# Cross-attention on eight cores: value matmuls in pairs of key tiles, and fewer, differently queued copies into the stacks

### What does this kernel compute?

```python
q = hidden_state @ Wq + bq
k = encoder_hidden_state @ Wk + bk
v = encoder_hidden_state @ Wv + bv
...
scores = jnp.einsum('bkgld,bksd->bkgls', q, k) * scale
scores = scores + encoder_attention_mask[:, :, None, :, :]
attn = jax.nn.softmax(scores, axis=-1)
out = jnp.einsum('bkgls,bksd->bkgld', attn, v)
out = out.transpose(0, 3, 1, 2, 4).reshape(b, l, H)
out = out @ Wo + bo
x = out + hidden_state
mu = jnp.mean(x, axis=-1, keepdims=True)
var = jnp.var(x, axis=-1, keepdims=True)
return (x - mu) * jax.lax.rsqrt(var + EPS) * gamma + beta
```

### What does the change do?

Copies into k_stack take two groups at once where both sit on the same partitions, so 24 issues become 15, and those of one stretch of q_stack (group 1) are issued by ScalarE's queue instead of SyncE's; a copy of the high part of q waits for that part alone. The value matmuls of key tiles 6 and 7 of the last round come in step 0, those of tiles 0 and 1 in step 2, and so on, with none in the odd steps (but for the last round, which stays as it was). In odd steps a row and the projection stand between the second and the third score instead, ahead of the transpose of the row maxima in step 5. Rows move from step 5 to steps 6 and 7 in part. VectorE splits off the low part of the next query weight in step 3, after that step's rows, instead of step 2. The first group's maxima are transposed in another bank and one third of a key tile earlier, and the projection of group 2 no longer waits for them. The diff, cut to its core:

```diff
--- before.py
+++ after.py
@@ -46,9 +46,10 @@
...
-Q_OUT_AT, WQ_HI_AT, WQ_LO_AT = 1, 7, 2
-
-ROWS_AT = [(1, 3, 2, 2, 1, 2, 2, 3)] * 5 + [(1, 3, 2, 2, 1, 3, 2, 2), (1, 2, 2, 2, 2, 0, 0, 0), (0,) * 8]
+Q_OUT_AT, WQ_HI_AT, WQ_LO_AT = 1, 7, 3
+
+VALUES_AT = ((6, 7), (), (0, 1), (), (2, 3), (), (4, 5), ())
+ROWS_AT = [(1, 3, 2, 2, 1, 1, 3, 3)] * 6 + [(1, 2, 2, 2, 2, 0, 0, 0), (0,) * 8]
...
 CHAINS = [5] * (NX - 2) + [4, 3]
 ADDS = [6] * (NX - 3) + [5, 4, 3]
-SUMS_AT = [(4,)] * (NX - 3) + [(3, 4), (3, 3, 3)]
...
         LAST = NX - 1
         ALL_ROWS = NX * ROWS
-        K_SETS = ((0, 1), (1, 4), (4, 6), (6, 8))
-        K_SET_OF = [i for i, (a, b) in enumerate(K_SETS) for _ in range(a, b)]
+        K_SETS = ((0,), (1, 5), (2, 6), (3, 7), (4,))
+        K_SET_OF = {g: i for i, groups in enumerate(K_SETS) for g in groups}
...
             def stack_k(i):
 
-                first, end = K_SETS[i]
-                for g in range(first, end):
-                    at = g * D % P
-                    for row, part in enumerate((k_out_hi, k_out_lo, k_out_hi)):
-                        sp.dma_start(f32(k_stack[row * D:(row + 1) * D, g]), f32(part[at:at + D, g * D // P])).then_inc(k_loaded[i], 16)
+                first, halves = K_SETS[i][0], len(K_SETS[i])
+                at, m = first * D % P, first * D // P
+                for row, part in enumerate((k_out_hi, k_out_lo, k_out_hi)):
+                    to = k_stack[row * D:(row + 1) * D, first:first + 4 * halves - 3:4]
+                    sp.dma_start(f32(to), f32(part[at:at + D, m:m + halves])).then_inc(k_loaded[i], 16)
 
             def stack_q(m):
 
-                sp.wait_ge(q_out2, m + 1)
+                sp.wait_ge(q_out1, m + 1)
                 if m == 0:
                     sp.wait_ge(k_projected, 4)
                 wait(sp, k_scored, EXPS * (m - 2))
                 for row, part in enumerate((q_out_hi, q_out_hi, q_out_lo)):
+                    if row == 2:
+                        sp.wait_ge(q_out2, m + 1)
                     for h in range(HEADS):
...
-            stack_k(1)
             load_mask(3)
             sp.wait_ge(wv_lo_done, 1)
             sp.wait_ge(k_out2, 4)
-            stack_k(2)
-            stack_k(3)
-            stack_q(1)
+            for i in range(1, len(K_SETS)):
+                stack_k(i)
...
                 size = len(terms) // QUARTERS
                 if part == 0:
                     pe.wait_ge(wq_lo_done, m + 1)
-                    if m == 2:
-                        pe.wait_ge(max_ready, 1)
-                    elif m > 2:
+                    if m > 2:
                         pe.wait_ge(q_out2, m)
                         wait(pe, o_lo_done, m - 3)
...
-                elif r == 1 and x > 1:
+                elif r == 1 and x > 0:
                     pe.wait_ge(max_ready, x)
                 wait(pe, q_maxed, ROWS * x + r - 1)
...
@@ -436,13 +430,14 @@
                     last = nc.tensor.matmul(v_bank(t), a[:, k, keys], w[:, k], start=n == 0, stop=n == len(terms) - 1)
                     if n == len(terms) - 1:
                         last.then_inc(v_projected, 1)
-                    if n % CT == CT - 1:
-                        score_rows("v", t, n // CT)
-                    if t == ST - 1 and n == 2 * CT - 1:
-                        pe.wait_ge(v_added, 6)
+                    if t == ST - 1 and n == 2 * CT:
                         pe.wait_ge(consts_set, 2)
                         pe.wait_ge(consts_in, 48)
                         turn_max(0)
+                    if n % CT == CT - 1:
+                        score_rows("v", t, n // CT)
+                    if t == ST - 1 and n == len(terms) - 1:
+                        pe.wait_ge(v_added, 6)
                         pe.wait_ge(ones_set, 1)
                         pe.wait_ge(mask_summed, NC * TT)
                         nc.tensor.matmul(out_ps[0:D, 0:TT * NC], ones[:], mask_abs[:], start=True, stop=True).then_inc(mask_met, 1)
...
+            def values(x, s):
+                for tile in (s - 1,) if x == LAST and s > 0 else VALUES_AT[s]:
+                    if tile < s:
+                        times_v(x, tile)
+                    elif x > 0:
+                        times_v(x - 1, tile)
+
+            def sums(x, s):
+                for n, at_s in enumerate(SUMS_AT[x]):
+                    if at_s == s:
+                        sum_keys(x, n)
+
             pe.wait_ge(v_added, ST)
             for x in range(NX):
                 for s in range(ST):
@@ -522,30 +529,22 @@
                     if wide(x, s):
                         score_k(x, s, 2)
                         score_k(x, s, 3)
-                    if s > 0:
-                        times_v(x, s - 1)
-                        if x == LAST:
-                            sum_last(s)
-                    elif x > 0:
-                        times_v(x - 1, ST - 1)
-                    if x > 0 and len(SUMS_AT[x - 1]) == 1 and s == SUMS_AT[x - 1][0]:
-                        sum_keys(x - 1, 0)
+                    values(x, s)
+                    if x == LAST and s > 0:
+                        sum_last(s)
+                    if x > 0:
+                        sums(x - 1, s)
+                    between = s % 2 == 1 or (x, s) == (0, 0)
+                    if between:
+                        begin_ahead(x, s, rows)
                     if s == TURN_AT and x < LAST:
                         turn_max(x + 1)
-                    if (x, s) == (0, 0):
-                        begin_ahead(x, s, rows)
                     if not wide(x, s):
                         score_k(x, s, 2)
                         score_k(x, s, 3)
-                    if (x, s) != (0, 0):
+                    if not between:
                         begin_ahead(x, s, rows)
-                    for ahead_x, r in rows[1:2]:
-                        score_q(ahead_x, r)
-                    if x > 0 and len(SUMS_AT[x - 1]) > 1:
-                        for n, at_s in enumerate(SUMS_AT[x - 1]):
-                            if at_s == s:
-                                sum_keys(x - 1, n)
-                    for ahead_x, r in rows[2:]:
+                    for ahead_x, r in rows[1:]:
                         score_q(ahead_x, r)
 
...
                 if m == 1:
                     act.wait_ge(q_projected, 1)
                 elif m == 2:
-                    for i, (first, end) in enumerate(K_SETS):
-                        act.wait_ge(k_loaded[i], 48 * (end - first))
+                    for loaded in k_loaded:
+                        act.wait_ge(loaded, 48)
...
             sum_mask(0)
             q_out(1)
+            for row, (part, written) in enumerate(((q_out_hi, q_out1), (q_out_hi, q_out1), (q_out_lo, q_out2))):
+                act.wait_ge(written, 2)
+                for h in range(HEADS):
+                    act.dma_start(f32(q_stack[1][row * D:(row + 1) * D, h]), f32(part[h * D:(h + 1) * D])).then_inc(q_loaded[1], 16)
...
 
@@ -810,8 +813,8 @@
                     dve.wait_ge(consts_set, 1)
                 early = x == 0 and r < EARLY_ROWS
                 if (x, r) == (0, EARLY_ROWS + 1):
-                    for i in range(2):
-                        dve.wait_ge(k_loaded[i], 48 * (K_SETS[i][1] - K_SETS[i][0]))
+                    for i in range(4):
+                        dve.wait_ge(k_loaded[i], 48)
...
@@ -893,11 +896,12 @@
                 rows("v", t, 1)
                 dve.wait_ge(v_projected, t + 1)
                 nc.vector.tensor_tensor(v_sb[:, t], v_bank(t), bv_r[:], ALU.add).then_inc(v_added, 1)
+                if t == ST - 1:
+                    low_max(0)
                 rows("v", t, 2)
                 if t == 5:
                     split_wq(2)
 
-            low_max(0)
             dve.wait_ge(mask_met, 1)
```

More of the change, by code:

```diff
@@ L61 @@
 ADDS = [6] * (NX - 3) + [5, 4, 3]
-SUMS_AT = [(4,)] * (NX - 3) + [(3, 4), (3, 3, 3)]
+SUMS_AT = [(4,)] * (NX - 3) + [(4, 4), (3, 3, 3)]
 LAST_PARTS = {5: (4,), 6: (5,), 7: (6,), 8: (7, CHAINS[-1])}
@@ L206, in cross_attention @@
         q_out1, q_out2, k_out1, k_out2, v_added = sem("q_out1"), sem("q_out2"), sem("k_out1"), sem("k_out2"), sem("v_added")
-        k_loaded = sems("k_loaded", 4)
+        k_loaded = sems("k_loaded", 5)
         bks_set, consts_set, ones_set = sem("bks_set"), sem("consts_set"), sem("ones_set")
@@ L242, in wide @@
             return at == start if first else at >= start
-        def max_bank(x):
-            return misc if x == 0 else sc_q[1]
         def scaled(x):
@@ L305, in store_max @@
             def store_max(x):
-                sp.wait_ge(max_ready, x + 1)
-                for part in range(2):
+                for part, written in enumerate((max_high, max_ready)):
+                    sp.wait_ge(written, x + 1)
                     sp.dma_start(f32(q_stack[x % 3][R3 + part:R3 + part + 1]).rearrange("o h (t l) -> o (h t) l", l=P),
@@ L402, in score_q @@
                     pe.wait_ge(q_loaded[x % 3], ring(x, 3, 192))
```

(11 more changed lines are left out.)

### What does the profiler show before the change?

How to read it: one execution, slowest core, us unless ns; L and a number is a source line. 1 busy time by engine, 2 the same in 40 slices (tenths; PEclk the granted TensorE clock), 3 DMA queues, 4 the chain that set the end, 5 groups by cost and what they waited for, 6 DMA issues and landing times.

```text
span 386.4 us, 5135 instructions; the slowest of 8 cores (380.3 to 386.4 us)
## 1 busy us (share of the span) xinstructions
PE 360.9 (93%) x1826; PEld 221.5 (57%) x1826; DVE 297.0 (77%) x432; ACT 196.4 (51%) x356; POOL 224.2 (58%) x93
## 2 busy tenths in 40 slices
PE   2999999878989999999999999999899999999992
PEld 2868999655546546544654653654444343478881
DVE  2685589754867996998899799797797547994974
ACT  4666421103665665666666556556575796521000
POOL 0000700000599799799799979979968949960000
PEclk9999999869999999999999999999899999999997
DMA  6999698400130040032013003002495230000121
GB/s 191 281 296 313 191 233 199 117 3 2 35 104 0 4 134 2 3 75 64 1 37 102 0 6 79 2 2 68 113 293 209 71 150 0 2 0 2 55 109 54
DMA packets 16173, 34.78 MB, mean 90 GB/s; under 512 B 3472, under 2 KB 5008, under 8 KB 15888
## 3 DMA queue, kind: packets, MB, share of 16 engines
q1 hardware_dynamic: 16144, 34.42, 30.5%
HBM read 22.75 MB, written 2.10 MB: 64 GB/s over the span
## 4 chain that ended last, share of the span: by engine, by line
PE 58%; SPq 15%; DVE 15%; issue 6%; DMA 4%; ACT 1%; DVEq 0%
PE sc_k L464 12%; PE sc_q L411 12%; PE out_misc L475 11%; PE out_misc L374 8%; SPq L303 8%; DVE junk L818 5%; SPq L293 4%; PE sc_q L555 3%; DMA x_raw<-xT 3%; PE out_misc L555 3%; PE sc_k L555 3%; PE sc_q L389 2%; DMA q_stack<-q_out_lo 2%; DVE wo_hi L868 1%; PE out_misc L488 1%
## 5 line engine op out<-in xcount | busy, mean ns | idle before, releaser
L742 POOL TENSOR_TENSOR probs<-probs 128x1024 f32<-128x1024 f32 x84 | 204.8, 2458 | 79.5 <-PE out_misc L475 63.1
L818 DVE CUSTOM_DVE_ANT_0 junk<-sc_q,mask_q 128x1024 bf16<-128x1024 f32 x122 | 145.3, 1219 | 40.8 <-PE sc_q L411 38.0
L669 ACT ACTIVATE probs<-sc_k 128x512 f32<-128x512 f32 x236 | 128.4, 597 | 85.9 <-PE sc_k L464 85.5
L411 PE MATMUL sc_q<-k_stack,q_stack 96*128 96x512 f32 x256 | 79.7, 413 | 6.7 <-DMA q_stack<-q_out_lo 2.9
L464 PE MATMUL sc_k<-q_stack,k_stack 98*128 98x512 f32 x236 | 84.7, 435 | 1.0 <-ACT probs L669 1.0
L464 PEld LDWEIGHTS sc_k<-q_stack,k_stack 98*128 98x128 f32 x236 | 40.1, 190 | 61.7 <-ACT probs L669 54.9
L475 PE MATMUL out_misc<-probs,v_sb 128*32 128x512 f32 x512 | 68.8, 609 | 0.1
L411 PEld LDWEIGHTS sc_q<-k_stack,q_stack 96*128 96x128 f32 x256 | 47.3, 196 | 22.9 <-DVE row_max L818 7.3
L735 POOL MEMSET k_stack<- 2x8192 f32 x1 | 6.9, 6933 | 40.4 <-DVE wv_lo L796 40.4
L859 DVE TENSOR_TENSOR probs<-probs 128x1024 f32<-128x1024 f32 x14 | 25.0, 1822 | 5.0 <-PE out_misc L475 5.0
L475 PEld LDWEIGHTS out_misc<-probs,v_sb 128*32 128x32 f32 x512 | 10.1, 108 | 20.2 <-issue 19.7
(11 more groups left out here) (113 smaller groups left out, 469.8 us busy)
## 6 DMA issues: line engine op xcount, KB each, us to landing
ctx_raw<-ctxT SPq DMA_DIRECT2D x16, 256.0 KB, 9.0
wq_raw<-wq SPq DMA_DIRECT2D x8, 512.0 KB, 3.7
q_stack<-q_out_hi SPq DMA_DIRECT2D x64, 64.0 KB, 2.0
wo_raw<-wo SPq DMA_DIRECT2D x8, 512.0 KB, 9.5
x_raw<-xT SPq DMA_DIRECT2D x4, 512.0 KB, 10.0
mask_q<-mask SPq DMA_DIRECT2D x4, 512.0 KB, 12.1
q_stack<-q_out_lo SPq DMA_DIRECT2D x32, 64.0 KB, 2.0
k_stack<-k_out_hi SPq DMA_DIRECT2D x16, 128.0 KB, 3.4
```

Source lines behind the costliest of these rows:

```text
L411: last = nc.tensor.matmul(sc_q[r % 2][:, f * CH:(f + 1) * CH], q_stack[x % 3][0:R3, h, t * P:(t + 1) * P], k_stack[0:R3, x, f * CH:(f + 1) ...
L669: nc.scalar.activation(probs[:, s, h], k_bank(x, s, h), ACT.Exp).then_inc(exp_done, 1)
L742: nc.gpsimd.tensor_tensor(flat(to)[:, cols], flat(tile)[:, cols], flat(to)[:, cols], ALU.add).then_inc(key_added, 1)
L818: nc.vector.tensor_tensor_reduce(out=(early_junk if early and r % 2 else junk[r % 2])[:], in0=sc_q[r % 2][:], in1=mask_q[:, t], scale=1.0, ...
```

### What were the times without the change?

| what | value |
|---|---|
| median of 3 runs | 386.26 us (385.74 to 386.30) |
| the profiled execution's own time | 388.15 us |
| its span on the slowest core | 386.4 us |
| spans of the eight cores | 380.3 to 386.4 us |
| TensorE busy | 360.9 us (93%) |
| VectorE, ScalarE, GpSimd busy | 297.0, 196.4, 224.2 us |

### Faster or slower?

The kernel now needs 4.9% more time.

The changed kernel is slower: 405.28 us median (404.36 to 412.86) against 386.0 us, a ratio of 1.0492 with a 95% interval of 1.0457 to 1.0526. Its profiled execution took 404.39 us, with a span of 402.6 us on core 0. The forecast had been 373.5 us.

The account below looks back on a forecast made before the run. TensorE was taken to bound the kernel, VectorE close behind. 386.3 us less 6 ahead of the rounds less 7 in them (1.0 us a round over seven) is 373.3 us; predicted 373.5 us, between 366 and 381 us.

Parts of the forecast that it names:

- pairing gains 1 us a round: In the rounds on TensorE: pairing value groups saves 0.2 to 0.3 us four times a round, near 1 us.
- its cost of 0.8 us a round: In odd steps: without the value group that covered the exponentials, scores in steps 3 and 5 wait for ScalarE, 0.8 us a round.
- The second tenth, for entering a group: On TensorE in the rounds: entering a value group costs about a tenth of a us, similar to leaving it (1.00 against 0.89 us).
- The way to a slower kernel: In the rounds: scores in three odd steps wait over 1 us each, rows bunch up; 3 us a round, about 392 us; slower 0.04.
- VectorE could follow: In the rounds: VectorE can keep up, as it waited 21.0 us for rows in 180 us.
- The row ahead of the transpose would cover TensorE's wait of 0.8 us a round: At the transpose of the maxima: the row covers TensorE's wait, 4.2 us in five rounds, 0.8 us each.
- Ahead of the rounds, 6 us were to be gained: Before the rounds: fewer issues and ScalarE's queue remove 3.7 us idle and most of 5.0 us slow clock; 6 of 8.7 us counted.

### Why was the prediction wrong?

- **The main cause.** The value matmuls in pairs are the largest part of what makes the kernel slower. Added alone to the kernel before, with everything else untouched, they took it from 385.9 to 407.4 us. A single value group stood between the second and the third score of each step, where TensorE would have waited for ScalarE's exponentials anyway. In step 3 of round 3 the third score started 1.16 us after the first with no group between them, held up by the exponentials, and 1.59 us after it with a group; the step took 2.93 us without and 3.10 us with the group. So in odd steps its removal left a wait, and the four odd steps of a round got only 0.7 us shorter in all. Over three rounds TensorE waited 4.7 us for exponentials, in nine places, where the kernel before has no such wait. In even steps the second group of a pair had no wait to fill, and the four even steps got 3.4 us longer.
- **The steps add up.** In the order in which the parts can be stacked, each by a kernel that was run: 386.2 us before; 387.3 with the copies and the rest of the part ahead of the rounds; 390.7 with the row plan, the later weight split and the sums; 416.3 with the pairs; 404.4 with the new order in odd steps. So 1.1, 3.4 and 25.6 us lost and 11.9 us won back: the pairs and the order that softens them cost 13.7 us of the 18.2 us, and all the rest 4.5 us. The parts are not independent: the pairs cost 8.6 us if the new order is there already, and the new order costs 5.1 us without the pairs.
- **The step that failed first: pairing gains 1 us a round, and its cost of 0.8 us a round stands beside it.** There was a gain, but half of it: two groups took 1.86 us up to the next full-width matmul (191.73 to 193.59 us) in place of 2 x 1.00 us, so 0.14 us a pair where 0.2 to 0.3 us had been counted. The second tenth, for entering a group, isn't in the traces: from a pair of scores to a value group it takes 0.56 to 0.60 us, and to a row 0.55 to 0.57 us. What turned the sign is the other side. The forecast priced the odd steps by new waits in steps 3 and 5 alone, and counted the group itself as time that leaves the odd step and arrives in the even one at no loss. What left was cover, not time. With the pairs alone a round of 32.1 us became 34.8 us.
- **The way to a slower kernel was named in the forecast.** It was scores in odd steps that wait for exponentials, and rows that bunch up, at 3 us a round and about 392 us in all, with a chance of 4% for any slower kernel. That is the mechanism that the runs show, and 3 us a round is near the 2.7 us of the pairs alone. The sum was wrong: 3 us in each of seven rounds are 21 us and give 407 us, not 392 us. The chance was far too small.
- **VectorE could follow, the forecast said, since it waited 21.0 us for rows.** It waited longer: over rounds 2 to 4 it went from 10.2 to 19.4 us, because a pair with the sums behind it keeps rows away for 2.7 us. Afterwards the rows come close together with only two banks for them, at one each 1.15 us, and TensorE waits for VectorE. Over three rounds TensorE's idle time went from 1.0 to 5.2 us.
- **The row ahead of the transpose would cover TensorE's wait of 0.8 us a round.** There was no such wait. The 4.2 us were the weight load's, and passed while TensorE ran the value group ahead of the transpose; in the kernel before, TensorE idled at the transpose for 0.1 us in round 0 and not at all in rounds 1 to 6. So this term was worth next to nothing. In round 6 of the changed kernel TensorE did wait there, for 1.65 us.
- **Ahead of the rounds, 6 us were to be gained.** The copies and what goes with them, tried alone, gave 387.3 us, a ratio of 1.003. Fewer issues and the second queue did bring the copies of group 1 into q_stack home sooner, at 70.0 us instead of 74.8 us, and took them off the chain. But the last copy into k_stack, which stood ahead of them in SyncE's queue before, now landed at 70.9 us instead of 66.4 us. The split of the next query weight waits for all of those; its high part ran at 71.0 us instead of 66.5 us, and VectorE held its rows behind the low part. TensorE idled for 3.9 us in one piece, where it had idled twice for 1.8 us, so the clock fell there again, to 0.81 over 18 us. Over the two stretches of 18 and 21 us the clock's loss went from 5.0 to 3.4 us and the idle time from 5.3 to 7.4 us. One wait was traded for another behind it, which the trace of before already held: ScalarE had waited 15.6 us for the same copies.
- **Not foreseen at all: round 6.** It lost 7.0 us. About 4.9 us of that are clock: 0.70 of full speed over 5 us and 0.67 over 10 us, each after TensorE had idled. Ahead of the second fall a pair and both sums kept rows away for 3.6 us, and the transpose then waited 1.65 us for the last maxima. With single groups in that round alone that wait was 0.66 us, the clock 0.94, and the kernel took 399.4 us, so 5.0 us less.
- **What stays open.** The row plan, the weight split in step 3 and both sums in step 4 cost 3.4 us together with single groups and the old order. They weren't tried apart. Nor were the second queue and the double size of the copies, so which of them made the copies into k_stack land later isn't shown. The part ahead of the rounds was measured with the copies' earlier waits inside the rounds in it.

### What carries over to other kernels?

Before moving work on the bounding engine, ask what waits while it runs: a group that fills a latency between two dependent steps is nearly free where it stands and costs its full length elsewhere. Look at start-to-start distances around it, not at its duration. Read a wait of the weight load as lost time only where the matmul behind it waits too. And when a wait is to be removed, read who waits for the same event next, as the same idle time can come back one instruction later.

### What did the runs show of the hardware?

With a second issuing queue, and copies of double size in the first, each copy took longer and another one was last. The twelve copies of group 1 on ScalarE's queue landed 8.4 and 10.5 us after issue at the median, where the same copies on SyncE's queue had needed 2.0 us, and issuing the last four kept ScalarE's queue for 8.3 us. They were home 4.8 us sooner all the same, and the copies into k_stack 4.5 us later. ScalarE did no computing for 14.3 us meanwhile. The Trainium skill, "DMA: Bandwidth & Descriptors", section "Issuing engines are not separate DMA queues", says that copies of all issuing engines run interleaved on the same DMA engines; these landings agree with it, as from 59 to 71 us copies of both queues landed in turn.

The clock can fall after a short idle time, but doesn't after each. With the part ahead of the rounds alone, TensorE had no matmul for 4.0 us near 72 us, and then its 128x256 matmuls started 0.21 us apart in place of 0.12 us. In round 6 of the changed kernel the windows ahead of the two falls held only 0.7 and 1.5 us of idle time, and TensorE's mean clock in the ones that followed was 0.70 and 0.67, a mix of its two levels of 1.2 and 2.4 GHz. In rounds 2 to 4 it idled for 5.2 us of 101.6 us and kept 2.4 GHz.
